# An order written out for the end of a batch pipeline in a cross-attention and expert kernel

**Profiler page.** How to read it: one execution, slowest core, us unless ns; L and a number is a source line. 1 busy time by engine, 2 the same in 40 slices (tenths; PEclk the granted TensorE clock), 3 DMA queues, 4 the chain that set the end, 5 groups by cost and what they waited for, 6 DMA issues and landing times.

```text
span 155.5 us, 4000 instructions
## 1 busy us (share of the span) xinstructions
PE 140.2 (90%) x1188; PEld 104.5 (67%) x1188; DVE 112.9 (73%) x366; ACT 101.2 (65%) x262; POOL 107.4 (69%) x190
## 2 busy tenths in 40 slices
PE   7873968979778999999999999999999999987993
PEld 5541544555545868687878787878787876876882
DVE  6479857999969979797979798878778864641211
ACT  2323489997787686979777777777666649235440
POOL 8225996978989997799968777777381965655110
PEclk9999699999999999999999999999999999999999
DMA  4985643621347072817182818181717245155331
GB/s 129 308 258 156 228 163 117 237 97 50 102 155 235 27 216 80 256 40 255 43 211 80 265 35 273 28 281 17 267 28 245 75 155 187 15 176 184 100 121 38
DMA packets 20229, 23.07 MB, mean 148 GB/s; under 512 B 3952, under 2 KB 15600, under 8 KB 20208
## 3 DMA queue, kind: packets, MB, share of 16 engines
q1 hardware_dynamic: 18352, 21.93, 44.5%
q10 hardware_dynamic: 1856, 0.88, 2.0%
HBM read 12.58 MB, written 2.10 MB: 94 GB/s over the span
## 4 chain that ended last, share of the span: by engine, by line
PE 67%; DVE 11%; POOL 8%; DMA 5%; issue 4%; ACT 3%; SPq 1%; ACTq 0%; POOLq 0%; DVEq 0%
PE bank_q L737 18%; PE bank_e L698 9%; PE bank_g L628 8%; PE bank_f L698 7%; DVE negmax L825 4%; PE bank_a L617 3%; PE bank_f L677 3%; PE bank_a L671 3%; PE bank_e L724 3%; PE bank_a L660 3%; DMA ctx_sb<-in_ctx_t 3%; DMA ew<-in_experts 2%; POOL xn L374 2%; PE bank_e L581 2%; PE bank_f L712 2%
## 5 line engine op out<-in xcount | busy, mean ns | idle before, releaser
L737 PE MATMUL bank_q<-ew,hid_t 128*128 128x128 f32 x256 | 34.7, 280 | 0.5 <-ACT hid_t L526 0.5
L737 PEld LDWEIGHTS bank_q<-ew,hid_t 128*128 128x128 f32 x256 | 30.9, 192 | 1.2 <-issue 1.2
L374 POOL TENSOR_SCALAR xn<-x,mv,rstd 128x128 f32<-128x128 f32 x32 | 25.3, 799 | 1.7
L414 POOL TENSOR_TENSOR x_b<-x,ew 128x256 f32<-128x256 f32 x16 | 11.7, 728 | 21.4 <-DMA ew<-in_experts 21.2
L526 ACT ACTIVATE hid_t<-bank_e,ew 128x256 f32<-128x256 f32 x32 | 13.7, 495 | 9.8 <-PE bank_e L698 9.8
L698 PE MATMUL bank_e<-xn_t,ew 128*128 128x256 f32 x64 | 17.7, 399 | 0.0
L628 PE MATMUL bank_g<-probs_t,v_all 128*32 128x256 f32 x256 | 17.1, 385 | 0.0
L698 PE MATMUL bank_f<-xn_t,ew 128*128 128x256 f32 x64 | 16.6, 381 | 0.1
L405 POOL TENSOR_TENSOR heads_n<-heads_t,inv_sum 128x256 f32<-128x256 f32 x16 | 10.1, 632 | 7.8 <-DVE inv_sum L897 7.8
L846 DVE TENSOR_TENSOR x<-bank_a,x_bo 128x256 f32<-128x256 f32 x16 | 6.7, 421 | 10.5 <-PE bank_a L671 10.5
L526 ACT ACTIVATE hid_t<-bank_f,ew 128x256 f32<-128x256 f32 x32 | 13.3, 465 | 1.6 <-PE bank_f L698 1.6
(11 more groups left out here) (86 smaller groups left out, 380.7 us busy)
## 6 DMA issues: line engine op xcount, KB each, us to landing
q_stack<-q_parts SPq DMA_DIRECT2D x48, 128.0 KB, 2.6
ew<-in_experts SPq DMA_DIRECT2D x16, 320.0 KB, 3.3
ew<-in_experts SPq DMA_DIRECT2D x16, 258.0 KB, 2.7
out_y<-y_sb SPq DMA_DIRECT2D x16, 128.0 KB, 3.2
x_sb<-in_x SPq DMA_DIRECT2D x2, 768.0 KB, 6.8
k_stack<-k_parts SPq DMA_DIRECT2D x6, 128.0 KB, 2.7
k_stack<-k_parts SPq DMA_DIRECT2D x3, 256.0 KB, 2.9
cst<-in_consts ACTq DMA_DIRECT2D x1, 260.0 KB, 4.1
```

Source lines behind the costliest of these rows:

```text
L374: nc.gpsimd.tensor_scalar(xn2[:, par, q, :], x1[:, n % NX, q, :], mv2[:, par, q, 0:1], rstd2[:, par, q, :], ALU.subtract, ALU.mult).then_i ...
L414: nc.gpsimd.tensor_tensor(x1_b2[:, n % 2], x1[:, n % NX], b2_of(n).unsqueeze(1).to_broadcast([P, QT, D]), ALU.add).then_inc(x1b2_done, 1)
L737: mm = nc.tensor.matmul(bank_q[:, 0, q * P:(q + 1) * P], hid_t[:, n % 2, c, q * P:(q + 1) * P], w2_of(n, c), start=(c == 0 and q == 0), st ...
```

**Old kernel.**

| what | value |
|---|---|
| time, median of 3 runs | 156.95 us (156.67 to 157.58) |
| time of the profiled execution | 157.29 us, span 155.5 us |
| TensorE busy | 140.2 us, 90% of the span |
| TensorE weight load, VectorE, ScalarE, GpSimd busy | 67%, 73%, 65%, 69% |
| granted TensorE clock, 104 to 155.5 us | 1.00 in every stretch |
| TensorE busy, 130 to 136, 136 to 142, 142 to 148, 148 to 155.5 us | 6.00, 5.06, 5.35, 4.60 us |
| expert weights, first transfer (258 KB) and second (320 KB), issue to landing | 2.7 and 3.3 us, medians |

**Computes.**

```python
h = layernorm(x)
Q = h @ Wq.T + bq                      # (16, 256, 128), 16 heads of width 8
K = ctx @ Wk.T + bk; V = ctx @ Wv.T + bv   # ctx: (16, 64, 128)
w = softmax(Q @ K.T / sqrt(8))         # per batch and head
x = x + (w @ V) @ Wo.T + bo
h = layernorm(x)
e = argmax(h.mean(axis=1) @ Wr + br)   # one expert of 8 for each batch
x = x + relu(h @ W1[e] + b1[e]) @ W2[e] + b2[e]   # hidden width 512
```

**Change tried.** The loop now ends with the step of the last batch, t = 15; on TensorE and VectorE it ends one step sooner. What follows is written out for every engine. On TensorE and VectorE it starts with the maxima of batch 15, and the attention of batches 14 and 15 is issued ahead of older batches' expert work. The transposed maxima of batch 15 go to `bank_c` in place of `bank_q`, the logits of the last four batches to `bank_c` in place of `bank_g`, and some waits follow. No arithmetic is added or taken away. The diff is cut to its changed lines, with the function or the engine's list that they stand in.

```diff
         def flat(bank):
...
-        STEPS = range(-3, B + 7)
+        STEPS = range(-3, B)
+        LAST = B - 1
...
         def live(n):
...
+        def maxt_bank(n):
+            return bank_c if n == LAST else bank_q
+        def logit_bank(n):
+            return bank_g if n < LAST - 3 else bank_c
...
         @block.sync
...
+                if t == LAST:
+                    stack_max(t)
...
+            store_y(LAST - 5)
+            load_expert(LAST - 3)
+            load_expert(LAST - 2)
+            store_y(LAST - 4)
+            load_expert(LAST - 1)
+            store_y(LAST - 3)
+            load_expert(LAST)
+            store_y(LAST - 2)
+            store_y(LAST - 1)
+            store_y(LAST)
...
         @block.gpsimd
...
+            normalise_heads(LAST - 1)
+            norm2(LAST - 2)
+            add_b2(LAST - 4)
+            normalise_heads(LAST)
+            norm2(LAST - 1)
+            norm2(LAST)
+            for n in range(LAST - 3, B):
+                add_b2(n)
...
             def max_transposed(n):
...
-                nc.scalar.copy(negmax_t[:, par, :], bank_q[0:2 * HEADS, 0, 0:P]).then_inc(maxt_done, 1)
+                nc.scalar.copy(negmax_t[:, par, :], maxt_bank(n)[0:2 * HEADS, 0, 0:P]).then_inc(maxt_done, 1)
...
         @block.scalar
...
+                if t == LAST:
+                    max_transposed(t)
...
-                if live(t):
+                if t < LAST and live(t):
...
+            relu(LAST - 5, 1)
+            for g in (0, 1, 3, 2):
+                exp_group(LAST, g)
+            xn2_transposed(LAST - 3)
+            relu(LAST - 4, 0)
+            relu(LAST - 4, 1)
+            xn2_transposed(LAST - 2)
+            relu(LAST - 3, 0)
+            relu(LAST - 3, 1)
+            xn2_transposed(LAST - 1)
+            xn2_transposed(LAST)
+            for n in range(LAST - 2, B):
+                relu(n, 0)
+                relu(n, 1)
...
             def logits(n):
...
-                pe.wait_ge(heads_out, min(n + 3, B))
-                if n + 3 > B:
+                if n < LAST - 3:
+                    pe.wait_ge(heads_out, n + 3)
+                elif n == LAST - 3:
+                    pe.wait_ge(maxt_done, B)
+                else:
...
-                nc.tensor.matmul(bank_g[:, 0, 0:NE], tok_sum[:, n % NX:n % NX + 1].to_broadcast([P, P]), const("wr"),
+                nc.tensor.matmul(logit_bank(n)[:, 0, 0:NE], tok_sum[:, n % NX:n % NX + 1].to_broadcast([P, P]), const("wr"),
...
             def scores_t(n, shalf):
...
+                elif shalf == 0:
+                    pe.wait_ge(x1_done, n - 1)
...
-                    if n >= 3:
+                    if 3 <= n < LAST:
...
             def project_o(n):
...
+                else:
+                    pe.wait_ge(x1_done, n)
...
             def transpose_max(n):
...
-                if live(n - 6):
+                if live(n - 6) and n < LAST:
...
-                nc.tensor.transpose(bank_q[0:2 * HEADS, 0, 0:P], negmax[:, n % 2].rearrange("p h q -> p (h q)"),
+                nc.tensor.transpose(maxt_bank(n)[0:2 * HEADS, 0, 0:P], negmax[:, n % 2].rearrange("p h q -> p (h q)"),
...
             def up(n, half):
...
-                    pe.wait_ge(xn2t_done, min(n + 2, B))
+                    pe.wait_ge(xn2t_done, B if n == LAST - 2 else min(n + 2, B))
+                    if n >= LAST - 1:
+                        pe.wait_ge(hid_done, 4 * (n - 1) + 2)
...
             def transpose2(n):
...
-                if n >= 2:
+                if n == LAST:
+                    pe.wait_ge(xn2t_done, n)
+                elif n >= 2:
...
             def down(n, half):
...
-                    if live(n + 5):
+                    if n + 5 < LAST:
...
-            for t in STEPS:
+            for t in STEPS[:-1]:
...
         @block.tensor
...
+            scores_for_max(LAST)
+            heads_product(LAST - 2)
+            transpose2(LAST - 4)
+            down(LAST - 6, 0)
+            down(LAST - 6, 1)
+            transpose_max(LAST)
+            logits(LAST - 4)
+            scores_t(LAST - 1, 0)
+            scores_t(LAST - 1, 1)
+            up(LAST - 5, 0)
+            project_o(LAST - 2)
+            up(LAST - 5, 1)
+            heads_product(LAST - 1)
+            scores_t(LAST, 0)
+            scores_t(LAST, 1)
+            transpose2(LAST - 3)
+            down(LAST - 5, 0)
+            down(LAST - 5, 1)
+            heads_product(LAST)
+            logits(LAST - 3)
+            project_o(LAST - 1)
+            up(LAST - 4, 0)
+            up(LAST - 4, 1)
+            transpose2(LAST - 2)
+            down(LAST - 4, 0)
+            project_o(LAST)
+            logits(LAST - 2)
+            up(LAST - 3, 0)
+            up(LAST - 3, 1)
+            down(LAST - 4, 1)
+            transpose2(LAST - 1)
+            down(LAST - 3, 0)
+            logits(LAST - 1)
+            down(LAST - 3, 1)
+            transpose2(LAST)
+            up(LAST - 2, 0)
+            logits(LAST)
+            up(LAST - 2, 1)
+            down(LAST - 2, 0)
+            up(LAST - 1, 0)
+            down(LAST - 2, 1)
+            up(LAST - 1, 1)
+            down(LAST - 1, 0)
+            up(LAST, 0)
+            down(LAST - 1, 1)
+            up(LAST, 1)
+            down(LAST, 0)
+            down(LAST, 1)
...
             def route_expert(n):
...
-                nc.vector.scalar_tensor_tensor(out=route[:], in0=bank_g[0:1, 0, 0:NE], scalar=1.0 / TOK,
+                nc.vector.scalar_tensor_tensor(out=route[:], in0=logit_bank(n)[0:1, 0, 0:NE], scalar=1.0 / TOK,
...
             def heads_by_feature(n):
...
-            for t in STEPS:
+            for t in STEPS[:-1]:
...
         @block.vector
...
+            for tile in MAX_ORDER:
+                reduce_max(LAST, tile)
+            heads_by_token(LAST - 2)
+            invert_sums(LAST - 2)
+            route_expert(LAST - 4)
+            add_y(LAST - 6)
+            heads_by_feature(LAST - 2)
+            add_x1(LAST - 2)
+            stats2_of(LAST - 2)
+            heads_by_token(LAST - 1)
+            invert_sums(LAST - 1)
+            heads_by_feature(LAST - 1)
+            add_y(LAST - 5)
+            heads_by_token(LAST)
+            invert_sums(LAST)
+            route_expert(LAST - 3)
+            add_x1(LAST - 1)
+            stats2_of(LAST - 1)
+            heads_by_feature(LAST)
+            add_x1(LAST)
+            stats2_of(LAST)
+            route_expert(LAST - 2)
+            add_y(LAST - 4)
+            route_expert(LAST - 1)
+            add_y(LAST - 3)
+            route_expert(LAST)
+            add_y(LAST - 2)
+            add_y(LAST - 1)
+            add_y(LAST)
...

```

**After the run.** The kernel now needs 0.57% more time.

The changed kernel takes 157.97 us (median of 19 runs, 157.08 to 158.75) against 156.99 us for the kernel before (19 runs, 155.96 to 157.69). The ratio is 1.0057 with an interval of 1.0034 to 1.0079: about 0.9 us slower. Its profiled execution took 157.97 us, with a span of 156.2 us.

The account below looks back on a forecast made before the run. TensorE was taken to set the pace, with about 33.3 us of work staying; new waits of 2.3 us against 1.83 us gave 0.5 us worse, the pieces 0.1 us better, so about +0.2 us: 157.1 us, range 156.2 to 158.0 us.

Parts of the forecast that it names:

- TensorE's old waits: TensorE's idle time from the last batch's maxima to its end: 0.57 + 0.78 + twice 0.24 us, 1.83 us at most to win.
- `bank_g` emptied by VectorE, batch 15's scores: Second half of batch 15's scores waits for VectorE's 0.715 us transpose of batch 14's heads, some 0.5 us uncovered.
- W1 of batch 12: First transfer lands near 135.1 us, TensorE would reach batch 12's first product near 134.4 us: a 0.65 us wait.
- `bank_q` emptied by VectorE: Second product of batch 12 waits about 0.25 us for VectorE to empty the bank.
- `bank_e` copied by ScalarE: First product of batch 13 waits for the copy of batch 15's transpose, 0.7 us with sum read and hand-overs.
- relu under the last product: The wait for relu under the second product shrinks to about 0.2 us at the very end.
- the two waits for GpSimd's second normalisation: TensorE's 0.57 + 0.78 us ahead of two transposes; to go as batch 14's and 15's attention runs about 2 us earlier.
- the five new waits: New TensorE waits in the written-out end, 0.5 + 0.65 + 0.25 + 0.7 + 0.2 = 2.3 us.
- The likeliest case: Whole kernel about 0.2 us slower, 157.1 us; chance 0.6 of staying within 0.5%.
- a sum of waits: TensorE's new waits of 2.3 us against the old 1.83 us: 0.5 us worse.
- a walk through the pieces: Adding up the pieces in their new order: 0.1 us better.
- the way to a faster kernel: TensorE reaches weights and copies later; idle time about 1.0 us, 156.1 us; chance 0.2 of faster by over 0.5%.

**Why the time came out slower, and what the prediction had right and wrong.**

**The main cause.** The written-out order takes away TensorE's old waits, 2.47 us between starts, and puts 3.77 us of new ones in their place, because steps stand directly or too soon behind the work of another engine that they wait for; small pieces give back 0.43 us, and 0.87 us is lost. With three of these waits covered by order alone (batch 15's transpose ahead of batch 12's last product half, batch 12's transpose between the halves of batch 15's scores, batch 12's router ahead of batch 15's heads) the kernel took 156.46 us, a ratio of 0.9965 to the kernel before (0.9939 to 0.9992), where the change as written has 1.0057. The same work in the same amount is 1.45 us shorter in the trace. The other new waits, 1.86 us by the table below, are read from the trace, and no run takes them away.

**The account.** It covers one stretch of the trace, from the start of batch 13's heads' product on TensorE to the start of the last addition on VectorE, 34.84 us before and 35.71 us after. The time between the starts of two TensorE instructions shows a wait whole, where the idle time in brackets shows part of it. The same step without a wait is 0.87 us for a half of the first product, 0.27 us for a pair of transposes, 0.14 us for the logits. Before, the steps ahead of the waits took 1.60, 1.81, 1.27 and 1.27 us in place of 0.87 us, 2.47 us lost. After, these are lost (us):

| wait of TensorE | predicted | idle in brackets | between starts |
|---|---|---|---|
| `bank_g` emptied by VectorE, batch 15's scores | 0.5 | 0.41 | 1.34 - 0.68 = 0.66 |
| W1 of batch 12 | 0.65 | 0.35 | 0.63 - 0.14 = 0.49 |
| `bank_q` emptied by VectorE | 0.25 | 0.35 | 0.72 - 0.27 = 0.45 |
| `bank_e` copied by ScalarE | 0.7 | 0.66 | 1.03 - 0.27 = 0.76 |
| relu under the last product | 0.2 | none | 2.29 - 2.06 = 0.23 |
| batch 15's four maxima in a row on VectorE, then the logits | none | none | 1.45 - 0.92 = 0.53 |
| relu of batch 11 ahead of batch 13's transpose | none | 0.24 | 1.26 - 0.87 = 0.39 |
| relu of batch 13 ahead of its product | none | none | 1.13 - 0.87 = 0.26 |

Else the same step of the kernel before is subtracted; the 0.92 us for the maxima are its logits, the scores of one batch and the transposed maxima, 0.14 + 0.67 + 0.11 us. The sum is 3.77 us against 2.47 us; small pieces give back 0.43 us, of which the second products have 0.32 us: that of batch 9 took 1.97 us before, with the logits between its halves, and 1.78 us after. The rest is the measured 0.87 us.

**Right.** That TensorE sets the pace and that the work stays; that the two waits for GpSimd's second normalisation go, though not for the reason given; and the five new waits, each at the step where it was put: predicted 2.3 us, measured 2.59 us between starts. The time, 157.97 us, lies just inside the range of 156.2 to 158.0 us, and that is in part luck. The predicted balance, 2.3 - 1.83 = 0.47 us, lacked the 1.18 us of three waits that it does not name and had the five 0.29 us too small; against that, the old waits were 0.64 us larger than taken, and small pieces gave back 0.43 us.

**Wrong.** The likeliest case was 0.2 us slower, within 0.5%, and it is 0.9 us slower. Three steps failed. The first: the likeliest case was put between a sum of waits (0.5 us worse) and a walk through the pieces (0.1 us better, its pieces not given). The sum has no term for three waits, the last three of the table, and the walk came out further off still. The largest, 0.53 us, comes from the maxima of batch 15: four in a row on VectorE (from 117.98 to 120.46 us) push the start of the emptying of `bank_g` for batch 13 from 119.18 us in the kernel before to 120.38 us, and batch 11's logits and batch 14's scores wait for it and for the route behind it. VectorE's timeline of the kernel before, then of the kernel after:

```profile
119.18 0.72 DVE L890 STREAM_TRANSPOSE heads_t<-bank_g 128x512 f32<-128x512 f32 x1 [0.32 <-PE bank_g L628]
```

```profile
119.78 0.68 DVE L927 TENSOR_REDUCE negmax<-bank_c 128x8 f32<-128x512 f32 x1
120.38 0.71 DVE L992 STREAM_TRANSPOSE heads_t<-bank_g 128x512 f32<-128x512 f32 x1
```

No run takes this wait away. The second step is the size of what is taken away: the waits of before were taken at their idle time in brackets, 1.83 us, and called the most that the change can win, where the starts show 2.47 us. That error made the change look worse and hid part of the first one.

The third step is the reason why the waits for GpSimd's second normalisation go: that batch 14's and 15's attention runs about 2 us earlier. Counted from the start of the stretch, batch 15's heads' product starts at 12.95 us before and 11.38 us after, 1.6 us earlier, but batch 14's at 6.53 and 6.88 us. VectorE's statistics, which the normalisation needs, were complete for batch 14 at 13.42 and 15.56 us, 2.1 us later, and for batch 15 at 19.25 and 18.34 us, 0.9 us earlier. The reason leaves out GpSimd's own order. Before, its addition of b2 for batch 13 stood ahead of batch 15's normalisation and sat idle for 1.60 us until the expert's transfer had landed, and the normalisation began 2.39 us after its statistics were complete. That of batch 14 began 3.26 us after its own, behind such an addition (3.00 us idle) and behind the step that normalises batch 15's heads. The written-out order puts both ahead of these additions, and each begins 0.08 us after its statistics. No run changes GpSimd's order alone on the kernel before, so what that is worth by itself is open. GpSimd's timeline for batch 15, before and then after:

```profile
139.00 0.73 POOL L414 TENSOR_TENSOR x_b<-x,ew 128x256 f32<-128x256 f32 x1 [1.60 <-DMA ew<-in_experts]
139.68 0.20 POOL L365 TENSOR_TENSOR ve<-mv,eps_sb 128x2 f32<-128x2 f32 x1
```

```profile
136.27 0.20 POOL L384 TENSOR_TENSOR ve<-mv,eps_sb 128x2 f32<-128x2 f32 x1
...
138.91 0.73 POOL L433 TENSOR_TENSOR x_b<-x,ew 128x256 f32<-128x256 f32 x1
```

Three figures have slips, none of which changes the account. Batch 15's maxima start on TensorE at 117.60 us and not at 117.8 us, which makes the work that stays 33.5 us and not 33.3 us. The terms for batch 12's W1 (131.7 + 1.25 - 0.4 + 2.7 us) give 135.25 us and not 135.1 us; it landed at 135.35 us. And the way to a faster kernel, with 0.65 us and half of 0.7 us covered, leaves 1.3 us of waits and not 1.0 us, so 156.4 us and not 156.1 us.

**What of the change pays.** By turns, a half of the second product of one batch and then a half of the first product of the next, a batch takes 3.52 us; in pairs it takes 3.99 us, and the changed kernel with pairs at its end took 158.77 us, a ratio of 1.0121 (1.0079 to 1.0162). The same alternation alone on the kernel before gained nothing: ratio 0.9982 (0.9945 to 1.0019), with an idle time of 0.50 us for batch 15's W1, which landed at 148.21 us. In the changed kernel two more halves of products stand between batch 15's logits and its first product, and no such idle time shows. So the change has a gain of 0.75 us at its end, which the new waits ahead of it give back and more.

**What hid behind a wait.** With batch 15's transpose alone moved ahead, so that only the wait for `bank_e` was covered, 0.82 us went from that place, 0.29 us came back behind it, and the kernel took 157.6 us (ratio 1.0052, 1.0025 to 1.0079): a shortening of the stretch by 0.49 us that its times can't tell from none. With all three waits covered 0.83 us went there and 0.19 us came back.

**A bank and a load.** The wait for `bank_e` is one for a bank and not for the data that was copied. The Trainium skill, page "PSUM — Partial Sum Buffer", section "PSUM bank collisions raise a hardware error", says to guard PSUM by bank and quadrant and not by address. This kernel guards `bank_e` by bank, and the wait at it is the 0.76 us between starts; the first product writes the half that is being copied too, so a guard by address would wait here as well. No run here lets two engines meet on one bank. The Trainium skill, page "DMA: Bandwidth & Descriptors", section "Rules for kernel authors", advises to issue a DMA early and to wait on it late. This case agrees: in the kernel with all three waits covered, batch 12's router stands ahead of one transpose and one reciprocal on VectorE and its logits ahead of batch 15's heads' product, and the 0.35 us of idle time for its 2.66 us load went.

**What to carry to other kernels.**

When an order is written out by hand, look at each step that needs another engine's answer to the step just issued, and put independent work between the two: a transpose, a product half or the logits was enough for each of three waits here, 1.45 us in all. On the engines that feed the slowest one, let nothing that waits for a load stand ahead of what it needs soon: before the change GpSimd began the last normalisation 2.39 us late that way. Bringing one chain forward also delays what its engine did in that place, so follow who needs the delayed results, the index of a weight load above all. Judge a change of some tenths of a us by a stretch of the trace between two named instructions, and count waits between starts.

**What was not expected of the hardware's behaviour.**

The idle time in brackets understates a wait of TensorE: it shows 0.66 us where the next start came 0.76 us late, and nothing where it came 0.53 us late in several small steps, as the modelled ends of matmuls overlap the next start. And a part of the trace between two named instructions was steadier than the time up to it: from batch 13's to batch 15's heads' product took 11.38, 11.38 and 11.37 us in the three kernels that have the same order there, in one trace of each, while the start of that part lay between 117.27 and 117.85 us.
